# Summing the first 75 target nodes of a graph layer from counts per source, relation and node

## What was changed

The first three groups (75 nodes) leave the loop. They become 15 groups of 5 nodes. For each chunk VectorE makes a one-hot of the source's place in its tile (125 columns, two chunks at once) and a one-hot of the key (source tile, node, relation; 800 columns of bf16). TensorE multiplies them in two matmuls of 400 columns, which gives, for each place in a tile, the counts per source tile, node and relation. ScalarE evicts the counts after each group of 5. After three such groups (15 nodes) TensorE multiplies the 20 tiles' counts, each 125 x 120 in f32, with the normalised rows in SBUF, and the result with the relations' weights per basis; VectorE sums the counts over the relations into the adjacency. No rows are gathered for these nodes. The gathers begin with group 3 instead, whose first ones go out ahead of this stage.

VectorE makes two more edge columns at the start (the key with the relation, and the place in the tile), which TensorE turns and ScalarE evicts. The group limits cover 112 groups instead of 100. What was staged in one piece of the adjacency area (edges, edge columns, limits, normalised rows) now lies in the parts of each of its 20 strips that the first 75 nodes don't use. Both other graph layers and all that follows are as before.

```diff
+FG = 3
+HGP, HSL = 5, 3
+HGN = FG * GP // HGP
+HBN = HGN // HSL
+HBW = HSL * HGP
+HKEYS = NT * HGP * R
+HK2 = HKEYS // 2
+NLIM = HGN + NGRP - FG
+VOFF = HGN - FG
...
+        strips = adj.anew().take(NT * NH).rearrange("p (s n) -> p s n", s=NT)
+        HEAD_AT, ROW_AT = FG * GP // 2 + 1, NH - ROW
+        STAGE = HEAD_AT + 2 * HBW * R
...
+        rows_out = strips[0:TP, :, ROW_AT:NH]
+        rows_out16 = adj.anew().take(NT * NH, TP, BF16).rearrange("p (s n) -> p s n", s=NT)[:, :, 2 * ROW_AT:2 * NH]
+        count_of = [strips[0:TP, :, HEAD_AT + i * HBW * R:HEAD_AT + (i + 1) * HBW * R] for i in range(2)]
+        strips_i = adj.anew().take(NT * NH, P, I32).rearrange("p (s n) -> p s n", s=NT)
+        edge_i = strips_i[0:TP, 0:3, STAGE:STAGE + CJ * P]
...
+        strips16 = adj.anew().take(NT * NH, P, BF16).rearrange("p (s n) -> p s n", s=NT)
+        head_hot = strips16[:, 0:4, 2 * STAGE:2 * STAGE + HKEYS]
+        src_hot = strips16[:, 0:4, 2 * STAGE + HKEYS:2 * STAGE + HKEYS + TP]
...
+    order.step(nc.vector.tensor_scalar(part_i[:, 2, :], edge_i[:, 2, :], 3277.0, None, ALU.mult))
+    order.step(nc.vector.scalar_tensor_tensor(out=edge_f[:, SRC_MOD, :], in0=part_i[:, 1, :], scalar=float(-TP),
+                                              in1=edge_f[:, SRC, :], op0=ALU.mult, op1=ALU.add))
+    dve.wait_ge(ld_rel, 32)
+    link(nc.vector.scalar_tensor_tensor(out=edge_f[:, HEAD_KEY, :], in0=edge_i[:, 1, :], scalar=1.0 / R,
+                                        in1=edge_f[:, DST, :], op0=ALU.mult, op1=ALU.add))
+    order.step(nc.vector.tensor_scalar(part_i[:, 2, :], part_i[:, 2, :], 14, None, ALU.logical_shift_right))
+    link(nc.vector.scalar_tensor_tensor(out=edge_f[:, HEAD_KEY, :], in0=part_i[:, 1, :], scalar=float(HGP),
+                                        in1=edge_f[:, HEAD_KEY, :], op0=ALU.mult, op1=ALU.add))
+    link(nc.vector.scalar_tensor_tensor(out=edge_f[:, HEAD_KEY, :], in0=part_i[:, 2, :], scalar=float(HKEYS // R - HGP),
+                                        in1=edge_f[:, HEAD_KEY, :], op0=ALU.mult, op1=ALU.add))
+    dve.sem_inc(edges_f, 1)
...
+    dve.wait_ge(edges_ev, 2 * 5)
+    from_reg, to_reg = dve.alloc_register("from"), dve.alloc_register("to")
+
+    def head_hots(h, col):
+
+        n = dve.snap(made, min_val=0, max_val=NGRP * PAD)
+        at = dve.snap(n % 2 * 2, min_val=0, max_val=2)
+        dve.wait_ge(head_used, n + 1)
+        nc.vector.tensor_tensor(src_hot[:, bass.ds(at, 2), :], node_no[:, 0:TP].unsqueeze(1).to_broadcast([P, 2, TP]),
+                                src_mod[:, bass.ds(col, 2)].unsqueeze(2).to_broadcast([P, 2, TP]), ALU.is_equal).then_inc(head_src, 1)
+        for u in range(2):
+            nc.vector.tensor_scalar(head_hot[:, bass.ds(at + u, 1), :].rearrange("p a n -> p (a n)"), node_no[:, 0:HKEYS],
+                                    head_key_of[:, bass.ds(col + u, 1)], -float(h * HKEYS),
+                                    ALU.subtract, ALU.is_equal).then_inc(head_key, 1)
+        dve.reg_add(made, made, 1)
+
+    def head_counts(b):
+        dve.wait_ge(head_ev, 2 * HSL * (b + 1))
+        with nc.allow_low_precision(reason="whole numbers of at most 254, tested by the row sums of the evictions"):
+            nc.vector.tensor_reduce(AT[:, :, b * HBW:(b + 1) * HBW], count_of[b % 2].rearrange("p t (n r) -> p t n r", r=R),
+                                    AX, ALU.add).then_inc(head_red, 1)
+
+    for h in range(HGN):
+        v = dve.value_load(visit[0:1, h:h + 1], min_val=VISIT_MIN, max_val=VISIT_MAX)
+        first = known(dve, from_reg, v & (FIRSTS - 1), 1, PRE + CH - 4)
+        end = known(dve, to_reg, first + (v >> 13), 5, PRE + CH)
+        with dve.Fori(first, end, 2) as c:
+            head_hots(h, c)
+        if h % HSL == 0 and h:
+            head_counts(h // HSL - 1)
+    head_counts(HBN - 1)
+    dve.reg_mov(made, 0)
+    dve.wait_ge(weight_ok, SETS)
...
+    for lane in range(FG, HEAD):
         hot_lane(0, 0, lane, lane % DEEP)
...
+    for n, (v, b, scale) in enumerate(((columns[3], 7, float(R)), (columns[4], 4, 1.0))):
+        act.wait_ge(edges_t, n + 4)
+        nc.scalar.activation(v[:, 0:4, :], bank[b][:, 0:4 * TP].rearrange("p (j q) -> p j q", j=4), ACT.Copy, scale=scale).then_inc(edges_ev, 1)
+        nc.scalar.activation(v[:, 4, :], bank[6 - n][:, 0:TP], ACT.Copy, scale=scale).then_inc(edges_ev, 1)
...
+    feed_most(FG)
+
+    def head_evict(h):
+        b, slot_at = h // HSL, h % HSL * HGP * R
+        act.wait_ge(head_sum, h + 1)
+        if b > 1 and h % HSL == 0:
+            act.wait_ge(hz, b - 1)
+            act.wait_ge(head_red, b - 1)
+        for i in range(2):
+            col = 2 * h + i
+            nc.scalar.activation(count_of[b % 2][:, i * NT // 2:(i + 1) * NT // 2, slot_at:slot_at + HGP * R],
+                                 bank[2 * (h % 2) + i][0:TP, 0:HK2].rearrange("p (t n) -> p t n", n=HGP * R), ACT.Copy,
+                                 accum_out=over[:, over_col(col):over_col(col) + 1]).then_inc(head_ev, 1)
+
+    def head_rows(b):
+        act.wait_ge(hz, b + 1)
+        nc.scalar.activation(zr, bank[4][0:HBW * R, 0:D], ACT.Copy).then_inc(hz_ev, 1)
+
+    def head_bases(b):
+        act.wait_ge(hs, b + 1)
+        for k in range(KD):
+            nc.scalar.activation(sumT[:, k, 0:NB, b * HBW:(b + 1) * HBW],
+                                 bank[5][:, k * QS * NB:k * QS * NB + HBW * NB].rearrange("p (n b) -> p b n", b=NB), ACT.Copy).then_inc(hs_ev, 1)
+
+    for h in range(HGN):
+        head_evict(h)
+        b = h // HSL - 1
+        if b >= 0 and h % HSL == 0:
+            head_rows(b)
+        if b >= 0 and h % HSL == 1:
+            head_bases(b)
+        if h == HSL:
+            act.wait_ge(x0_t, 1)
+            nc.scalar.activation(sumT[:, :, NB, :], bank[6][:, 2 * P:2 * P + KD * TP].rearrange("p (k n) -> p k n", k=KD),
+                                 ACT.Copy).then_inc(xn_ok, 1)
+    head_rows(HBN - 1)
+    head_bases(HBN - 1)
+    feed_rest()
+    for g in range(FG + 1, FG + AHEAD):
         feed_most(g)
-        if g < AHEAD - 1:
+        if g < FG + AHEAD - 1:
             feed_rest()
-    for lane in range(HEAD):
+    for lane in range(FG, HEAD):
...
+    pe.wait_ge(edges_f, 4)
+    for n, (i, b, ready) in enumerate(((1, 7, 2 * 3), (4, 4, 2 * 3))):
+        pe.wait_ge(edges_ev, ready)
+        for j in range(CJ):
+            dst = bank[b][:, j * TP:(j + 1) * TP] if j < CJ - 1 else bank[6 - n][:, 0:TP]
+            last = nc.tensor.transpose(dst, edge_f[:, i, j * P:(j + 1) * P], ident[0:TP, 0:TP])
+        last.then_inc(edges_t, 1)
...
+    def head_visits(h, new=False):
+
+        n = pe.snap(summed, min_val=0, max_val=NGRP * PAD)
+        at = pe.snap(n % 2 * 2, min_val=0, max_val=2)
+        pe.wait_ge(head_src, n + 1)
+        for u in range(2):
+            pe.wait_ge(head_key, n * 2 + (u + 1))
+            w = src_hot[:, bass.ds(at + u, 1), :].rearrange("p a n -> p (a n)")
+            for i in range(2):
+                last = mm(bank[2 * (h % 2) + i][0:TP, 0:HK2], w,
+                          head_hot[:, bass.ds(at + u, 1), i * HK2:(i + 1) * HK2].rearrange("p a n -> p (a n)"),
+                          start=new and u == 0, stop=True, skip_group_check=True)
+        last.then_inc(head_used, 1)
+        pe.reg_add(summed, summed, 1)
+
+    def head_products(b):
+        pe.wait_ge(head_ev, 2 * HSL * (b + 1))
+        pe.wait_ge(ln_nrm, NT)
+        if b:
+            pe.wait_ge(hz_ev, b)
+        for t in range(NT):
+            last = mm(bank[4][0:HBW * R, 0:D], count_of[b % 2][:, t, :], rows_out[:, t, 0:D], start=(t == 0), stop=(t == NT - 1))
+        last.then_inc(hz, 1)
+
+    def head_basis(b):
+        pe.wait_ge(hz_ev, b + 1)
+        pe.wait_ge(diag_made, 1)
+        if b:
+            pe.wait_ge(hs_ev, KD * b)
+        for k in range(KD):
+            last = mm(bank[5][:, k * QS * NB:(k + 1) * QS * NB], zr[:, k * P:(k + 1) * P],
+                      comp_diag[0:HBW * R, :, :].rearrange("p q b -> p (q b)"), start=True, stop=True)
+        last.then_inc(hs, 1)
+
+    for h in range(HGN):
+        v = pe.value_load(visit[0:1, h:h + 1], min_val=VISIT_MIN, max_val=VISIT_MAX)
+        visits = known(pe, to_reg, v >> 13, 4, PRE + CH)
+        if h >= 2:
+            pe.wait_ge(head_ev, 2 * (h - 1))
+        head_visits(h, True)
+        with pe.Fori(2, visits, 2):
+            head_visits(h)
+        mm(bank[2 * (h % 2) + 1][0:TP, 0:2], zeros[:, 0:TP], zeros[:, 0:2], start=False, stop=True, skip_group_check=True).then_inc(head_sum, 1)
+        b = h // HSL - 1
+        if b >= 0 and h % HSL == 0:
+            head_products(b)
+            if b == 0:
+                for k in range(KD):
+                    last = nc.tensor.transpose(bank[6][:, 2 * P + k * TP:2 * P + (k + 1) * TP], rows_out[:, 0, k * P:(k + 1) * P],
+                                               ident[0:TP, 0:TP])
+                last.then_inc(x0_t, 1)
+        if b >= 0 and h % HSL == 1:
```

(97 more changed lines are left out.)

47 lines of the change are left out of this document (30 added, 17 removed).

## The program it belongs to

```python
x = normal(2500, 256)
src = randint(80000 values, 0 to 2499)
dst = (2500 * uniform(80000) ** 2).astype(int32)      # then sorted, src with it
etypes = randint(80000 values, 0 to 7)
...
def _L0_gnn_ref(x, src, dst, etypes, basis, comp, loop_weight, bias_param):
    W = jnp.einsum('rb,bio->rio', comp, basis)         # 8 relations, 4 bases
    H = jnp.einsum('ni,rio->nro', x, W)
    msg = H[src, etypes]
    agg = jax.ops.segment_sum(msg, dst, num_segments=N_NODES)
    return agg + x @ loop_weight + bias_param
...
x = x + _L0_gnn_ref(_layernorm(x), src, dst, edge_type_8, ...)
x = x + ffn(_layernorm(x))                             # rows kept by rank of a gate
x = x + gin(_layernorm(x), edge_index, ...)            # agg = segment_sum(x[src], dst), twice
x = x + moe(_layernorm(x))
```

## Where the time went without the edit

| | |
|---|---|
| time, median of 3 runs | 1713.92 us (1711.76 to 1718.92) |
| profiled execution, its own time | 1711.95 us |
| its span | 1710.3 us |
| mean granted TensorE clock | 0.956 of full |
| busy: TensorE | 1389.1 us (81%) |
| busy: VectorE | 839.0 us (49%) |
| busy: GpSimd | 647.9 us (38%) |
| busy: ScalarE | 424.6 us (25%) |

### Its profile

The page is one execution under the profiler, slowest core; times in us unless marked ns, Lnnn a source line. Parts: engine busy times, 40 slices in busy tenths (PEclk is TensorE's granted clock), DMA queues, the critical chain, the costliest instruction groups (busy, mean ns, idle before and its releaser), DMA issues.

```text
span 1710.3 us, 33676 instructions
## 1 busy us (share of the span) xinstructions
PE 1389.1 (81%) x5682; PEld 771.9 (45%) x5683; DVE 839.0 (49%) x2560; ACT 424.6 (25%) x1338; POOL 647.9 (38%) x694
## 2 busy tenths in 40 slices
PE   2766768788888788777887858989599979997998
PEld 1523334344444445444544534556244444445555
DVE  7355555555555455454554468952620150004666
ACT  3211222222222232232232322221100140004433
POOL 3377777777766655555455540000000000000000
PEclk7699999999999999999999989999699999999999
DMA  5344444444444433333233320000000000001000
GB/s 135 108 131 130 130 132 130 130 131 131 131 113 112 118 98 97 85 99 107 81 89 91 87 57 0 1 1 12 18 1 0 0 1 0 0 0 49 13 24 24
DMA packets 46365, 119.54 MB, mean 70 GB/s; under 512 B 12322, under 2 KB 25513, under 8 KB 46269
## 3 DMA queue, kind: packets, MB, share of 16 engines
q0 software_dynamic: 30480, 102.46, 21.8%
q1 hardware_dynamic: 15789, 16.15, 3.4%
HBM read 112.81 MB, written 5.76 MB: 69 GB/s over the span
## 4 chain that ended last, share of the span: by engine, by line
PE 36%; issue 32%; DVE 14%; POOL 7%; DVEq 4%; DMA 4%; ACTq 1%; ACT 1%; POOLq 0%; SPq 0%
PE bank L1389 9%; POOL mid L453 6%; PE bank L1384 6%; PE bank L1414 5%; DMA mid<-h_table,slots 4%; DVE rows L711 3%; PE bank L1595 3%; PE bank L1478 2%; DVE rows L712 2%; DVE low L792 2%; DVEq L725 2%; DVE low L789 2%; PE bank L1468 2%; PE bank L1576 1%; PE bank L1630 1%
## 5 line engine op out<-in xcount | busy, mean ns | idle before, releaser
L453 POOL DMA_INDIRECT mid<-h_table,slots x625 | 599.1, 959 | 344.5 <-ACT slots L1085 212.9
L1389 PE MATMUL bank<-mid,rows 128*100 x1552 | 482.3, 393 | 0.0
L711 DVE TENSOR_SCALAR rows<-rows,low 128x500 bf16<-128x500 uint16 x776 | 292.8, 377 | 361.2 <-PE bank L1389 319.5
L1384 PE MATMUL bank<-rows,mid 128*128 128x500 bf16 x776 | 299.8, 386 | 203.4 <-DVE rows L711 115.7
L1549 PE MATMUL bank<-adj,mid 125*128 (+1 forms) x1200 | 257.3, 376 | 10.4 <-DVE mid L872 9.8
L1384 PEld LDWEIGHTS bank<-rows,mid 128*128 x776 | 74.6, 96 | 420.7 <-issue 402.2
L1389 PEld LDWEIGHTS bank<-mid,rows 128*100 128x100 f32 x1552 | 222.7, 169 | 67.2 <-issue 14.8
L712 DVE SCALAR_TENSOR_TENSOR rows<-node_no,dst_of,low 128x100 f32 (+1 forms) x776 | 244.8, 315 | 0.0
L1085 ACT ACTIVATE slots<-src_of (+1 forms) x631 | 129.0, 205 | 388.1 <-PE bank L1389 310.8
L1549 PEld LDWEIGHTS bank<-adj,mid 125*128 (+1 forms) x1200 | 116.6, 97 | 150.5 <-DVE mid L872 10.1
L436 POOL TENSOR_TENSOR rstd<-veps,half 125x4 f32 (+1 forms) x20 | 20.2, 1010 | 320.8 <-DVE veps L547 320.8
(11 more groups left out here) (255 smaller groups left out, 1197.1 us busy)
## 6 DMA issues: line engine op xcount, KB each, us to landing
mid<-h_table,slots POOLq DMA_INDIRECT x625, 2.9
h_table<-adj SPq DMA_DIRECT2D x5, 560.0 KB
X<-in_x SPq DMA_DIRECT2D x5, 448.0 KB
out_dram<-X SPq DMA_DIRECT2D x5, 448.0 KB
mid<-in_L_ffn_w SPq DMA_DIRECT2D x2, 1024.0 KB
rows<-in_L_gnn_basis SPq DMA_DIRECT2D x1, 1024.0 KB
adj<-in_L_ffn_eW SPq DMA_DIRECT2D x1, 512.0 KB
adj<-in_L_ffn_eb SPq DMA_DIRECT2D x1, 500.0 KB
```

The lines of the kernel that those rows point to most:

```text
L453: pool.indirect_dma_start(ring[:, u, :], None, h_table, bass.IndirectOffsetOnAxis(slots[:, u:u + 1], 0)).then_inc(gathered[u], 16)
L711: nc.vector.tensor_scalar(hot_key[:, u, :], key_win[:, deep, :], key_of[:, c], None, ALU.is_equal).then_inc(key_hot, 1)
L1384: mm(bank[deep][:, 0:KEYS], ring16[:, at, 2 * D:2 * ROW].rearrange("p a n -> p (a n)"), hot_key[:, u, :], start=new and u == 0, stop=True, ...
L1389: mm(bank[3 + deep][0:BW, 0:D], hot_rel[:, u, :], ring[:, at, 0:D].rearrange("p a n -> p (a n)"), start=new and u == 0, stop=True, skip_gr ...
```

## Timing with the edit

Run time went up by 0.81%.

The changed kernel takes 1725.85 us (median of 9 runs, 1723.91 to 1734.62) beside 1711.87 us for the kernel before in the same comparison: ratio 1.0081, 95% interval 1.0060 to 1.0102. It is 0.8% slower. The profiled execution has a span of 1726.0 us beside 1710.3 us.

A forecast was written before the change was run, and what follows sets the result against it. Gathers were taken to bound the kernel where the change acts, and VectorE what replaces them. The terms -139 + 133 + 4 - 4 - 9 = -15 us gave 1699 us, range 1670 to 1726.

The forecast's parts named there:

- its end: Behind the group loop: no term in the sum, which stops at -15 us with the chunks after the first 108.
- the counting stage: What replaces the first three groups: about 132 visits in 15 groups, bound by VectorE, 133 us.
- Removed work: First three groups, 108 chunks bound by gathers from 71 to about 209 us: some 139 us removed.
- Gathers bound the first groups, and VectorE would bound their replacement: Where the change acts: one gather per 1.25 us sets the pace before, VectorE at 1.4 us per pair after.
- The products with their last evictions: TensorE's 20 f32 matmuls, five times, 9.3 us: four cost about 4 us each, the last, with evictions, 13.
- The pairs and the turns between groups: VectorE's one-hots in the new stage: 1.4 us per pair, 92 us in all, plus 0.8 us per group turn.
- Extra setup: At the start: the extra edge columns add 4 us.
- The 4 us to be won by not waiting for the first gathers: At the new stage's start: with no first gathers to wait for, the earlier start gives back 4 us.
- Group 3 to the end of the loop: Group 3 finds its slots filled; the 156 chunks take some 186 us in place of 195, 9 us less.
- The rival that was named: In the new stage TensorE gets half its clock, five products take 18.6 us each, about 1745 us; slower given 0.20.

## Review

### Why the prediction was wrong

The forecast was 1699 us and faster with a chance of 0.62; the kernel became slower, at 1725.85 us. 1726 was the upper edge of the range, so it just holds the time, but by luck: for a reason that the text did not have.

**The main cause of the outcome is padding in the gather ring.** GpSimd gathers in whole laps of 25 slots. The kernel before needs 625 gathers, 25 laps without remainder. With the first 75 nodes taken out it needs 516 and does 525. The nine useless gathers run at the tail of the group loop, and 15 small loads of bias columns stand behind them in the same queue, so VectorE waits 15.33 us for the last of them before the next stage; before, they had landed and it waited for none. Of this, 2.4 us is that the last load landed in 5.2 us and not in 2.8, beside 2.1 MB of weights. Leaving out only these nine gathers brought the changed kernel from 1725.85 to 1711.02 us, ratio 1.0000 to the kernel before. Moving only the loads ahead of the gathers brought it to 1713.36 us, and the same move in the kernel before changed nothing (1712.58 us). Adding a lap of 25 useless gathers to the kernel before, with nothing else changed, cost 35.8 us (1748.77 beside 1713.01 us).

**Two steps of the prediction failed.** The first is its end: it summed the group loop and took what follows as unchanged. The kernel text showed `laps` as a rounded count, and the page before showed x625, a multiple of 25; neither was followed to the work behind the loop on the same engine. This step was worth 14.8 us. The second is the size of the counting stage, put at 133 us and measured at 148.3 us. Without the padding the changed kernel only drew level with the one before, and the 15 us that it was to gain were still missing: the group loop ended 1 us earlier and not 15.

The Trainium skill, Perfetto Trace Analysis, in its section DMA Instruction — SWDGE (GPSIMD), on GpSimd's software DMA, says that the profiler's end of such an instruction is the end of writing its descriptors, and not of moving the data. The trace agrees: the last load shows 0.58 us of GpSimd time from 1010.69 us on, and VectorE is released by it only at 1015.99 us.

**The terms of the sum, one by one.**

- Removed work, put at 139 us: right. The first three groups took 138.1 us (69.6 to 207.7). The start near 71 us was misread: the first gather began at 66.0 us, and 71.32 is only where the chain passes over to GpSimd.
- Gathers bound the first groups, and VectorE would bound their replacement. The first half was right: before, 20.6 of TensorE's 25.6 us of waiting there ended on landings. The second does not fit the traces. VectorE's own pace was near the forecast, 1.35 us a pair beside 1.4 (seen with half of the counting matmuls left out, where it waited for nothing), but with all of them, in the first group TensorE started a pair only every 1.52 us (1.03 us of matmuls and 0.47 between them), and VectorE waited 0.4 us a pair for it. No run tested this alone.
- The counting stage, put at 133 us, took 148.3 (71.5 to 219.8). The products with their last evictions were put at 29 us, 4 for each of the first four blocks. Leaving out 19 of 20 of them alone made the stage 31.9 us shorter, and behind each of those four blocks VectorE stood for 6.7 to 7.2 us. The pairs and the turns between groups were put at 104 us. With the products left out the stage still took 116 us, 3.4 of them products. So the products were some 3 to 6 us over and the rest 9 to 12. Of the latter about 7 us are 65 pairs at 1.5 us and not 1.4; the others no run took apart.
- Extra setup, put at 4 us: 6.2 us (41.0 to 47.2). The six new passes over the edge columns took 4.2 us on VectorE (four of 0.82 us and two of 0.49); 1.3 us more had been lost ahead of them. The 4 us to be won by not waiting for the first gathers came (69.6 became 71.5, not 75.8).
- Group 3 to the end of the loop, put at 9 us less: 13.1 us less (782.4 to 769.3). The forecast took the filled slots to free this stretch from the gathers' pace. It did not: from 225 to 400 us GpSimd issued 139 gathers beside 140 before, idle mostly for issue alone. The gain is the head start of the rows already there. That 156 chunks would take 186 us rested on a number of visits that the text did not give, and the stretch taken as TensorE's alone had 23.4 us in which TensorE waited for VectorE.

Against the forecast of -15 us at the end of the loop, the start was 1.9 us over, the counting stage against what it replaced 16.2 (10.2 more and not 6 less), and the stretch behind it 4.1 under: -1.0 us. Then come the 15.3 us of waiting for the small loads, and about 1.4 us more up to the end of the span, which no run took apart. In the 40 us behind that wait TensorE's granted clock was 0.68, beside 0.79 in the kernel before, after it had stood idle longer. The kernel before with 25 useless gathers shows the same 0.68 and 1.3 us more.

**What the forecast and the change both left unused.** The ring has 25 slots, but only 17 gathers went out for group 3, by 94.5 us. GpSimd then stood idle for 124.68 us, waiting for ScalarE to fill more slots:

```profile
219.15 0.94 POOL L499 DMA_INDIRECT mid<-h_table,slots  x1 [124.68 <-ACT slots L1183]
```

At 1.25 us a gather the eight empty slots are about 10 us of head start, by estimate; no run tried it.

**The rival that was named**, a counting stage at half the clock, did not happen: the granted clock was 0.91 to 1.00 from 80 us on and a block of products took 8.9 us. It did show in one run, though. With half of the counts' columns left out the clock stayed at half (0.50) from 80 to 100 us and below 0.75 until 220 us, and the stage took 5.5 us longer for doing less. The run was not repeated. The Trainium skill, TensorE: Matmul & The Clock Gate, in What's actually happening, says that the throttled state is the default and activity releases it; by that, less work can cost time, and this trace agrees.

### What to carry to other kernels

When a change alters a count that a loop rounds up to whole laps of a ring, work out the remainder and look at what the same engine does next: padding that nobody reads can still delay what queues behind it. Put loads that don't depend on a long loop ahead of it, where their engine is idle, and give the padding a wait of its own if its buffer is used again. A sum of stage times has to end at the first event of the next stage, not at the last one of the stage that was changed.

### What the runs showed of the hardware

- The same small loads of columns, 0.5 to 4 KB each and issued by GpSimd, landed 2.3 to 2.9 us after their issue in the kernel before. In the changed kernel three of the first four landed in 2.4 to 3.6 us, and the later ones, beside SyncE's 2.1 MB of weights, in 4.8 to 6.6 us, the last one in 5.2. Fifteen of them took GpSimd 10.7 us of issue. A gather of 128 rows of 1280 bytes landed in a median of 2.9 us.
- In one run, taking half of the counting matmuls away kept TensorE at 1.2 GHz (granted 0.50) from 80 to 100 us, where the full set had been granted 0.92 of 2.4 GHz, and made a stage of 148 us some 5.5 us longer.
- VectorE's one-hot of 800 columns took 0.42 us in the counting stage, most of it beside an idle GpSimd. The 0.48 us had been worked out from 0.41 us for 500 columns beside a busy GpSimd; a one-hot of 500 columns beside an idle one took 0.34 us (210.16 us of the changed kernel's trace).
